# Two more tables looked up by matmul in the first turn of a DLRM tower, in place of four gathers

## The chip, the cores and the metric

The kernel runs on one core of one Trainium2 chip. The metric is the device time of one execution in microseconds; the median of three runs is given. TensorE (PE), VectorE (DVE), ScalarE (ACT), GpSimd (POOL) and SyncE (SP) each run their own instruction queue in order and wait for one another by semaphores.

## What is computed

A batch of 2048 samples has 26 ids each and a dense vector of 128 numbers. Each id picks a row of 128 fp32 numbers from its table. The 27 vectors of a sample are multiplied with one another pair by pair, and the 351 products, with the dense vector, go through three layers.

```python
e = jnp.stack([tbl_0[ids[:, 0]], ..., tbl_25[ids[:, 25]]], axis=1)   # 2048 x 26 x 128
combined = jnp.concatenate([dense[:, None, :], e], axis=1)           # 2048 x 27 x 128
inter = jnp.einsum('bfd,bgd->bfg', combined, combined)
z = jnp.concatenate([dense, inter[:, iu0, iu1]], axis=1)             # pairs f < g
h = jnp.concatenate([z, dense], axis=1)                              # 607 wide
h = jnp.maximum(h @ W_top1 + b_top1, 0.0)                            # 512
h = jnp.maximum(h @ W_top2 + b_top2, 0.0)                            # 256
y = h @ W_top3
```

Most tables have 1000 or 1250 rows. Tables 23 and 24, with which the change deals, have 1000 rows.

## The kernel before, in words

The batch is cut into 8 turns of 256 samples (`TURNS`, `SPAN`), and each turn into two halves `b` of 128. The vectors of a turn end in the tile `vecT`, with the 128 numbers of a vector on the partitions. They get there in two ways.

**Gathers.** 16 tables (`GATHER_TABLES`) are read by indirect DMAs that GpSimd issues, one for each half and table (line 304), 32 a turn and 256 in all. The rows land in `rows[b]` with a sample on each partition. TensorE transposes them in packs of four tables (`transpose`, line 352) into the banks `psG` (half 0) and `psT` (half 1), and ScalarE or VectorE moves a pack to `vecT` (`pack`, lines 721 and 542). `gathered[b][k]` counts the landed rows of pack `k`, `pack_ready` the transposed packs; from turn 1 on GpSimd waits for the latter before it overwrites `rows`.

**Look-ups.** 10 tables (`LOOKUP_TABLES`), each of 1000 rows, stay in SBUF, 8 rows to a partition. SP's queue loads the ids of 256 samples, repeated on all partitions; ScalarE spreads them to a PSUM bank (`spread_ids`, line 682; in turn 0 `spread_first_ids`, line 671, from the tile `first_ids`), VectorE compares them with the row numbers, which gives a tile of ones and zeros (`make_onehot`, line 534; there are three such tiles, `HOTS`), and TensorE multiplies it with the table, 8 blocks of rows (`look_up`). The result lies in one half of `psT`, in turn with the other half, and ScalarE moves it (`move_lookup`, line 708). To be exact and fast, a table is split into two rounded terms, `table_high` and `table_low`, and each block takes two matmuls (lines 336 and 337). The first four tables are looked up in turn 0 as raw fp32 rows (line 333, `RAW`), while ScalarE and VectorE make the split terms of all of them (`high_item`, line 690; `raw_to_bank`, line 700; `low_table`, line 559).

**The order on TensorE in a turn** (`lookups_and_packs`): seven look-ups, packs 0 and 1 of half 0, an eighth look-up, packs 2 and 3, two look-ups. Then the pair products of half 0 (`gram`, line 374; the moves of its results are at lines 729, 735 and 512), the packs of half 1, its pair products. From turn 1 on the layers of the turn before stand between these. Pair products of half 0 wait until the last packs and look-ups and the dense vectors are in `vecT` (`gram_ready_to_go`). In turn 0 the first packs wait for nothing of an earlier turn, and all packs of half 1 are moved by ScalarE.

SP's queue issues the loads in the order in which they are written: ids of the gathers, tables 0, 4, 1, the ids of look-ups 4 to 9 (768 KB; the four ahead of them come by ScalarE's queue), seven more tables of 512 KB, dense vectors, weights, then the ids of turn 1. Every queue's order is written out by hand. `w1_high` and the like are the split weights; `terms_high` and `terms_low` are the split terms of the pair products, which are first written in turn 1, when turn 0's layers begin.

Of the kernel before, what the change touches and what calls it, by code (L numbers as in the profile page):

```python
# [4 lines left out]
P = 128  # L5
D = 128
BATCH = 2048
TURNS = 8
SPAN = 2 * P
# [9 lines left out]

FIRST_IDS = [(0, 1), (1, 4), (4, LOOKUPS)]  # L20

COUPLES = -(-LOOKUPS // 2)
BANK_LOADS = [len(range(n, COUPLES, 2)) for n in range(2)]
GATHER_TABLES = [t for t in range(TABLES) if t not in LOOKUP_TABLES]
GATHERS = len(GATHER_TABLES)

# [38 lines left out]

def build(nc, dense_t, gather_ids, lookup_ids, gather_tables, lookup_tables, w_terms, w2, b2, w3, out):
    fp32, f32r, i32 = mybir.dt.float32, mybir.dt.float32r, mybir.dt.int32
# [3 lines left out]
    with ExitStack() as ctx:  # L71
# [14 lines left out]
        h1_high = sbuf("h1_high", [P, CHUNKS1, SPAN], f32r)  # L86
        h1_low = sbuf("h1_low", [P, CHUNKS1, SPAN], f32r)
        terms_high = sbuf("terms_high", [P, 2, TERMS, P], f32r)
        terms_low = sbuf("terms_low", [P, 2, TERMS, P], f32r)
# [3 lines left out]
        with ExitStack() as early:  # L93
            first_ids = sbuf("first_ids", [P, LOOKUPS, SPAN], i32, stack=early)
        gsb = sbuf("gsb", [P, VECTORS, P])
# [25 lines left out]
        psM = psum("psM", [P, 2, 512])  # L121

        idx_in = [sem(f"idx_in{n}") for n in range(2)]
        first_ids_in = [sem(f"first_ids_in{n}") for n in range(len(FIRST_IDS))]
# [52 lines left out]
        def pack_moved(turn, b, k):  # L177

            if k in V_PACKS[b]:
                each = [len(v) for v in V_PACKS]  # L180
                return vector_packs, turn * sum(each) + b * each[0] + V_PACKS[b].index(k) + 1
            each = [len(s) for s in S_PACKS]
            return scalar_packs, turn * sum(each) + b * each[0] + S_PACKS[b].index(k) + 1

        def pack_bank(b, k):
# [34 lines left out]
        def _(sp):  # L220
# [24 lines left out]
            for n in (5, 2, 6, 3, 7, 8, 9):  # L245
                load_table(sp, n)
            load_dense(0)
            sp.dma_start(idx[:, 2:, :], gather_ids[:, 2:, :]).then_inc(idx_in[1], 16)
# [4 lines left out]
            sp.dma_start(w3s[:, :], w3).then_inc(constants_in, 16)  # L253
            sp.dma_start(b2s[:, :], b2).then_inc(constants_in, 16)
            load_ids(1, 1)
            load_ids(1, 0)

# [26 lines left out]
        @block.gpsimd  # L284
        def _(pool):
            pool.memset(ident[:, :], 0.0).then_inc(ident_zeroed, 1)
            pool.iota(row_number[:, :], pattern=[[1, BLOCKS]], base=0, channel_multiplier=BLOCKS,
                      allow_small_or_imprecise_dtypes=True)\
                .then_inc(row_number_ready, 1)
            pool.wait_ge(ident_zeroed, 1)  # L290
            pool.affine_select(out=ident[:, :], in_=ident[:, :], compare_op=ALU.not_equal, fill=1.0,
                               base=0, pattern=[[-1, P]], channel_multiplier=1).then_inc(ident_ready, 1)

            pool.wait_ge(idx_in[0], 16)
            for turn in range(TURNS):
# [12 lines left out]

            pool.wait_ge(scalar_gram, 4 * TURNS)
            pool.wait_ge(vector_gram, 4 * TURNS)  # L310
            for t in POOL_TRIPLES:
                spread_triple(pool, 1, t, pool_spread_in)

        @block.tensor
        def _(pe):
            def look_up(turn, u, first=False):
# [21 lines left out]
                last.then_inc(looked_up, 1)  # L338

            def transpose(turn, b, k, first=False):  # L340
                pe.wait_ge(gathered[b][k], (turn + 1) * (16 * pack_slots(k)))

# [8 lines left out]
                for s in range(pack_slots(k)):  # L351
                    last = pe.transpose(pack_bank(b, k)[:, s * P:(s + 1) * P], rows[b][:, k * PACK + s, :], ident[:, :])  # L352
# [162 lines left out]

        def pack_places(b, k):
            n = pack_slots(k)
            return (vecT[:, b * P:(b + 1) * P, 1 + k * PACK:1 + k * PACK + n],
                    pack_bank(b, k)[:, 0:n * P].rearrange("d (s p) -> d p s", s=n))

        @block.vector
        def _(dve):
            def make_onehot(turn, u, first=False):
# [8 lines left out]
                elif not first:  # L532
# [5 lines left out]
                                  ALU.is_equal).then_inc(onehot_ready, 1)  # L538

            def pack(turn, b, k):  # L540
                dve.wait_ge(pack_ready, turn * (2 * PACKS) + b * PACKS + k + 1)
                dve.tensor_copy(*pack_places(b, k)).then_inc(vector_packs, 1)

# [67 lines left out]
            low_table(2)  # L611
            low_table(3)
            make_onehot(1, 1)

# [51 lines left out]
        def _(act):  # L666
            def spread_first_ids(q):
                if q >= 2:
# [3 lines left out]
                   .then_inc(ids_spread[q % 2], 1)  # L672

            def spread_ids(turn, q):

# [27 lines left out]
            def move_lookup(turn, u, first=False):  # L703
                act.wait_ge(looked_up, turn * LOOKUPS + u + 1)
                if u == 0 and not first:
# [13 lines left out]
            def pack(turn, b, k, moved=scalar_packs):  # L719
                act.wait_ge(pack_ready, turn * (2 * PACKS) + b * PACKS + k + 1)  # L720
                act.activation(*pack_places(b, k), ACT.Copy).then_inc(moved, 1)  # L721

# [226 lines left out]
```

## Time and profile before

| what | us |
|---|---|
| median of 3 runs | 351.18 (350.76 to 351.68) |
| the profiled execution | 350.92 |
| its span, first to last instruction | 349.1 |
| around the span | 1.8 |
| TensorE busy | 333.3 (95%) |
| VectorE busy | 264.2 (76%) |
| GpSimd busy | 245.8 (70%) |
| ScalarE busy | 196.5 (56%) |

Busy time leaves out what an engine spends on register, branch and semaphore instructions and on issuing ordinary DMAs. Matmuls overlap, so the duration of one (0.28 us for a 128x256 term) is longer than the step from one to the next (0.12). A row of TensorE that says x64 merges 64 of them; its duration runs from the first start to the last end. The chain of work that ended last consists of TensorE (41%), GpSimd (37%), issue (13%, time in which the engine waited for nothing that the profile shows) and DMA (4%). The granted clock of TensorE is 1.00 in nearly all of the span.

### The profile page before, as it was taken

The page shows a single profiled execution, that of the slowest core. Times are in us where ns is not written, and L with a number is a line of the kernel's source. Part 1 is how long each engine was busy: PE and PEld are TensorE (multiplying, and loading weights), DVE is VectorE, ACT ScalarE, POOL GpSimd, SP SyncE. Part 2 cuts the span into 40 slices and gives each one's busy share as a digit, 9 for nine tenths or more (in the row PEclk, how much of TensorE's full clock was granted, in tenths as well). Part 3 has the DMA queues.
Part 4 walks back from the last instruction along what each step waited for, and adds up shares of the span by engine and source line. Part 5 has one row for each costly group of instructions (what it writes and reads, how often), then busy time and mean ns, then how long its engine had stood idle before and what let it go on. Part 6 is the DMA issues. An engine that isn't in the chain of part 4 may idle for free.

```text
span 349.1 us, 10547 instructions
## 1 busy us (share of the span) xinstructions
PE 333.3 (95%) x4338; PEld 322.9 (92%) x4338; DVE 264.2 (76%) x221; ACT 196.5 (56%) x358; POOL 245.8 (70%) x267
## 2 busy tenths in 40 slices
PE   7998779999999999999999999999999999999986
PEld 7797779999999999999999999999899999999986
DVE  7999769996697867976698767968689666964421
ACT  4689968765347444565447544574537544473522
POOL 6777777777777777777777777777777777777020
PEclk9999989999999999999999999999999999999999
DMA  7996324352334333352333423342332523222100
GB/s 289 389 371 210 90 61 110 99 160 61 103 102 129 84 79 96 88 158 57 101 105 81 129 71 95 98 146 62 105 82 80 152 59 100 72 68 55 37 23 2
DMA packets 22509, 38.89 MB, mean 111 GB/s; under 512 B 6892, under 2 KB 11740, under 8 KB 22492
## 3 DMA queue, kind: packets, MB, share of 16 engines
q1 hardware_dynamic: 13762, 21.26, 19.2%
q0 software_dynamic: 8320, 16.83, 18.7%
q10 hardware_dynamic: 410, 0.59, 0.5%
q8 instruction: 9, 0.15, 0.2%
q14 instruction: 8, 0.07, 0.1%
HBM read 35.52 MB, written 0.01 MB: 102 GB/s over the span
## 4 chain that ended last, share of the span: by engine, by line
PE 41%; POOL 37%; issue 13%; DMA 4%; DVE 3%; ACT 1%; DVEq 0%; ACTq 0%; POOLq 0%
POOL rows L304 37%; PE psT L336 9%; PE psT L337 8%; PE psT L374 4%; PE psT L333 4%; PE psG L374 3%; DMA rows<-tbl,idx 3%; DVE onehot L534 2%; PE psM L392 2%; PE psM L397 2%; PE psM L393 2%; PE psT L352 1%; PE psG L352 1%; PE psM L408 1%; PE psM L410 1%
## 5 line engine op out<-in xcount | busy, mean ns | idle before, releaser
L304 POOL DMA_INDIRECT rows<-tbl,idx x256 | 242.9, 949 | 79.4 <-issue 75.9
L534 DVE TENSOR_TENSOR onehot<-psI,row_number 128x2048 fp32r<-128x2048 f32 x79 | 177.3, 2281 | 24.8 <-ACT psI L682 13.3
L336 PE MATMUL psT<-onehot,table_high 128*128 128x256 f32 x608 | 149.3, 287 | 2.6 <-issue 1.9
L337 PE MATMUL psT<-onehot,table_low 128*128 128x256 f32 x608 | 146.8, 283 | 0.0
L336 PEld LDWEIGHTS psT<-onehot,table_high 128*128 128x128 f32 x608 | 116.2, 191 | 4.6 <-issue 3.7
L337 PEld LDWEIGHTS psT<-onehot,table_low 128*128 128x128 f32 x608 | 116.4, 191 | 0.0
L708 ACT ACTIVATE vecT<-psT 128x256 f32<-128x256 f32 x80 | 51.0, 637 | 58.2 <-PE psT L337 51.0
L374 PE MATMUL psT<-vecT 128*59 128x54 f32 x1024 | 32.4, 224 | 2.6 <-ACT vecT L708 1.4
L374 PEld LDWEIGHTS psT<-vecT 128*59 128x59 f32 x1024 | 30.4, 139 | 4.8 <-issue 1.6
L374 PE MATMUL psG<-vecT 128*59 128x54 f32 x1024 | 30.5, 218 | 0.0
L729 ACT ACTIVATE gsb<-psT 27x432 f32<-27x432 f32 x32 | 16.7, 522 | 23.1 <-PE psT L374 19.8
L374 PEld LDWEIGHTS psG<-vecT 128*59 128x59 f32 x1024 | 29.1, 134 | 0.0
L392 PE MATMUL psM<-terms_high,w_high 128*128 128x256 f32 x112 | 28.6, 288 | 0.0
L393 PE MATMUL psM<-terms_high,w_low 128*128 128x256 f32 x112 | 27.9, 282 | 0.0
L512 DVE COPY gsb<-psT 27x432 f32<-27x432 f32 x32 | 19.4, 606 | 11.2 <-PE psT L374 7.9
L592 DVE SCALAR_TENSOR_TENSOR h_low<-psM,h_high 128x256 fp32r<-128x256 f32 x30 | 12.7, 422 | 17.6 <-ACT h_high L762 17.4
L762 ACT ACTIVATE h_high<-psM 128x256 fp32r<-128x256 f32 x30 | 11.5, 384 | 25.5 <-PE psM L397 23.3
L682 ACT ACTIVATE psI<-ids 128x512 f32<-128x512 int32 x35 | 23.4, 669 | 2.1 <-DMA ids<-lookup_ids 2.1
L729 ACT ACTIVATE gsb<-psG 27x432 f32<-27x432 f32 x32 | 16.7, 521 | 9.7 <-PE psG L374 9.5
L392 PEld LDWEIGHTS psM<-terms_high,w_high 128*128 128x128 f32 x112 | 21.3, 190 | 0.4
L721 ACT ACTIVATE vecT<-psG 128x512 f32<-128x512 f32 x32 | 21.3, 741 | 0.0
L393 PEld LDWEIGHTS psM<-terms_high,w_low 128*128 128x128 f32 x112 | 21.3, 190 | 0.0
(82 smaller groups left out, 389.9 us busy)
## 6 DMA issues: line engine op xcount, KB each, us to landing
ids<-lookup_ids SPq DMA_DIRECT2D x35, 256.0 KB
raw_table<-tbl SPq DMA_DIRECT2D x10, 512.0 KB, 10.9
rows<-tbl,idx POOLq DMA_INDIRECT x256, 2.5
raw_w<-w_terms SPq DMA_DIRECT2D x5, 256.0 KB, 15.4
terms<-dense_t SPq DMA_DIRECT2D x8, 128.0 KB
first_ids<-lookup_ids SPq DMA_DIRECT2D x1, 768.0 KB, 8.7
terms<-gsb SPq DMA_DIRECT2D x16, 39.0 KB
terms<-gsb SPq DMA_DIRECT2D x16, 36.0 KB
```

The lines of the kernel that those rows point to most:

```text
L304: pool.indirect_dma_start(out=rows[b][:, s, :], out_offset=None, in_=table, in_offset=bass.IndirectOffsetOnAxis(ap=idx[:, 2 * turn + b, s: ...
L336: pe.matmul(o, table_high[u][:, k, :], hot, start=k == 0, stop=False)
L337: last = pe.matmul(o, table_low[u][:, k, :], hot, start=False, stop=k == BLOCKS - 1)
L374: last = pe.matmul(gram_banks(r)[64 * t:64 * t + PAIR_WIDE, h, g * 2 * VECTORS:(g + 1) * 2 * VECTORS], vecT[:, at:at + 2, :].rearrange("d ...
L392: pe.matmul(o, w1_high[:, j, w], terms_high[:, :, j, :], start=j == 0, stop=False)
L393: pe.matmul(o, w1_low[:, j, w], terms_high[:, :, j, :], start=False, stop=False)
L512: return move(gsb[ROWS * b:ROWS * b + VECTORS, :, at:at + PAIRS].rearrange("f v (h g) -> f v h g", h=2), gram_banks(r)[ROWS * q:ROWS * q + ...
L534: dve.tensor_tensor(onehot[u % HOTS][:, :, :], (psM[:, 0, 0:SPAN] if first and u == 0 else psI[n][:, u % 2, :]) .unsqueeze(1).to_broadcast ...
L682: act.activation(psI[q % 2][:, 0:n, :], ids[q % 2][:, 0:n, :], ACT.Copy).then_inc(ids_spread[q % 2], 1)
L708: act.activation(vecT[:, :, 1 + GATHERS + u], psT[:, u % 2, 0:SPAN], ACT.Copy)\
L721: act.activation(*pack_places(b, k), ACT.Copy).then_inc(moved, 1)
L729: last = move_gram(lambda to, of: act.activation(to, of, ACT.Copy), b, r, q)
```

## The change

In turn 0 tables 23 and 24 (`EARLY_TABLES`) are not gathered but looked up by matmul, from raw fp32 rows in new tiles `early_table0` and `early_table1`. These lie in the SBUF place of `terms_high` and `terms_low`, which nothing uses in turn 0. The two tables become the last two of the gather order, so the last pack of each half has two vectors in place of four in turn 0, and GpSimd issues 28 gathers in that turn; later turns have all 32. Their ids come with the third load of look-up ids (1024 KB in place of 768). The two tables, 512 KB each, are loaded behind table 9. ScalarE spreads their ids to `psI[1]` behind the move of look-up 6; VectorE makes their one-hots behind that of look-up 9; TensorE multiplies behind look-up 9, ahead of the pair products of half 0; ScalarE moves the two results. The ids of turn 1's first two couples swap their places: couple 0 is loaded and spread first, and couple 1 is spread once both early one-hots are made, as it uses the same bank. VectorE makes the second one-hot of turn 1 only when both early look-ups are done, since it uses the same tile.

```diff
+EARLY_TABLES = [23, 24]
+EARLY = len(EARLY_TABLES)
+FIRST_IDS = [(0, 1), (1, 4), (4, LOOKUPS + EARLY)]
+GATHER_TABLES = [t for t in range(TABLES) if t not in LOOKUP_TABLES + EARLY_TABLES] + EARLY_TABLES
...
+        with ExitStack() as early:
+            early_table = [sbuf(f"early_table{e}", [P, BLOCKS, D], stack=early) for e in range(EARLY)]
         terms_high = sbuf("terms_high", [P, 2, TERMS, P], f32r)
...
             for n in (5, 2, 6, 3, 7, 8, 9):
                 load_table(sp, n)
+            for e in range(EARLY):
+                sp.dma_start(early_table[e][:, :, :].rearrange("p k d -> p (k d)"), early_tables[e])\
+                  .then_inc(early_in[e], 16)
...
+            load_ids(1, 0)
             load_ids(1, 1)
-            load_ids(1, 0)
...
-                    for s, table in enumerate(gather_tables):
+                    for s, table in enumerate(gather_tables if turn else gather_tables[:GATHERS - EARLY]):
...
+            def look_up_early(e):
+                pe.wait_ge(lookup_moved, LOOKUPS - 1 + e)
+                pe.wait_ge(early_in[e], 16)
+                pe.wait_ge(early_onehot_ready, e + 1)
+                for k in range(BLOCKS):
+                    last = pe.matmul(psT[:, e % 2, 0:SPAN], early_table[e][:, k, :],
+                                     onehot[(LOOKUPS + e) % HOTS][:, k, :].bitcast(fp32),
+                                     start=k == 0, stop=k == BLOCKS - 1)
+                last.then_inc(early_looked_up, 1)
...
             lookups_and_packs(0, True)
+            for e in range(EARLY):
+                look_up_early(e)
+            pe.wait_ge(early_moved, EARLY)
             gram_ready_to_go(0, 0)
...
+            def make_early_onehot(e):
+                dve.wait_ge(early_ids_spread, 1)
+                dve.wait_ge(looked_up, LOOKUPS - HOTS + e + 1)
+                dve.tensor_tensor(onehot[(LOOKUPS + e) % HOTS][:, :, :],
+                                  psI[1][:, e, :].unsqueeze(1).to_broadcast([P, BLOCKS, SPAN]),
+                                  row_number[:, :].unsqueeze(2).to_broadcast([P, BLOCKS, SPAN]),
+                                  ALU.is_equal).then_inc(early_onehot_ready, 1)
...
                 make_onehot(0, u)
+            for e in range(EARLY):
+                make_early_onehot(e)
             low_table(0)
...
             low_table(3)
+            dve.wait_ge(early_looked_up, EARLY)
             make_onehot(1, 1)
...
+            def spread_early_ids():
+                act.wait_ge(onehot_ready, 2 * (COUPLES - 1))
+                act.activation(psI[1][:, 0:EARLY, :], first_ids[:, LOOKUPS:LOOKUPS + EARLY, :], ACT.Copy)\
+                   .then_inc(early_ids_spread, 1)
...
+            def move_early_lookup(e):
+                act.wait_ge(early_looked_up, e + 1)
+                act.activation(vecT[:, :, 1 + GATHERS - EARLY + e], psT[:, e % 2, 0:SPAN], ACT.Copy)\
+                   .then_inc(early_moved, 1)
...
                     spread_first_ids(u // 2 + 2)
+                elif u % 2 == 0:
+                    spread_early_ids()
...
             move_lookup(0, MID, True)
-            spread_ids(1, 1)
             for k in range(2, PACKS):
                 pack(0, 0, k)
             move_lookup(0, MID + 1, True)
-            spread_ids(1, 0)
             move_dense(0)
             high_item(RAW - 2)
+            spread_ids(1, 0)
             move_lookup(0, MID + 2, True)
+            act.wait_ge(early_onehot_ready, EARLY)
+            spread_ids(1, 1)
             raw_to_bank(1)
+            for e in range(EARLY):
+                move_early_lookup(e)
             high_item(RAW - 1)
             gram(0, 0, 0, True)
```

## Rows read from the trace of the kernel before

**Rows 1.** The page, part 1: busy us (share of the span) xinstructions.

```profile
PE 333.3 (95%) x4338; PEld 322.9 (92%) x4338; DVE 264.2 (76%) x221; ACT 196.5 (56%) x358; POOL 245.8 (70%) x267
```

**Rows 2.** View of waits: who waited for whom, us, times, longest us.

```profile
POOL rows L304 <- issue: 75.9, 249, 0.3
```

**Rows 3.** Timeline of GpSimd, turn 0: start us, us, engine, line, operation.

```profile
5.76 0.94 POOL L304 DMA_INDIRECT rows<-tbl,idx  x1 [0.30 <-issue]
...
42.02 0.95 POOL L304 DMA_INDIRECT rows<-tbl,idx  x1 [0.30 <-issue]
```

**Rows 4.** Timeline of TensorE, turns 1, 2 and 7; in brackets idle time before.

```profile
83.00 1.03 PE L352 MATMUL psT<-ident,rows 128*128 128x128 f32 x8
...
87.74 1.94 PE L374 MATMUL psT<-vecT 128*59 128x54 f32 x64
...
92.08 0.38 PE L336 MATMUL psT<-onehot,table_high 128*128 128x256 f32 x1 [0.33 <-issue]
...
105.62 1.03 PE L352 MATMUL psG<-ident,rows 128*128 128x128 f32 x8
...
122.62 1.04 PE L352 MATMUL psT<-ident,rows 128*128 128x128 f32 x8
...
127.74 0.47 PE L374 MATMUL psT<-vecT 128*59 128x54 f32 x9
...
292.33 0.38 PE L336 MATMUL psT<-onehot,table_high 128*128 128x256 f32 x1 [0.29 <-issue]
...
322.88 1.04 PE L352 MATMUL psT<-ident,rows 128*128 128x128 f32 x8
...
328.07 0.43 PE L374 MATMUL psT<-vecT 128*59 128x54 f32 x8
```

**Rows 5.** Timeline of TensorE, turn 0 and the start of turn 1.

```profile
14.21 7.14 PE L333 MATMUL psT<-onehot,raw_table 128*128 128x256 f32 x32 [0.73 <-issue]
...
21.01 0.47 PE L336 MATMUL psT<-onehot,table_high 128*128 128x256 f32 x1
...
31.51 1.21 PE L352 MATMUL psG<-ident,rows 128*128 128x128 f32 x8 [1.09 <-ACT vecT L721]
...
37.97 1.94 PE L374 MATMUL psT<-vecT 128*59 128x54 f32 x64 [1.43 <-ACT vecT L708]
...
44.54 0.66 PE L352 MATMUL psT<-ident,rows 128*128 128x128 f32 x4 [0.77 <-DMA rows<-tbl,idx]
...
46.33 3.24 PE L374 MATMUL psT<-vecT 128*59 128x54 f32 x64 [1.14 <-ACT vecT L721]
...
51.24 0.39 PE L336 MATMUL psT<-onehot,table_high 128*128 128x256 f32 x1
...
65.67 1.04 PE L352 MATMUL psG<-ident,rows 128*128 128x128 f32 x8
```

**Rows 6.** Stretch of 2 to 30 us; at the end clock, DMA share, GB/s.

```profile
2.00:30.00 28.00, 26.39 (x156) 24.00 (x155) 26.28 (x17) 21.47 (x29) 20.56 (x22) 1.00 1.03 373
```

**Rows 7.** Timeline of ScalarE, turn 0.

```profile
12.65 1.06 ACT L690 ACTIVATE table_high<-raw_table 128x1024 fp32r<-128x1024 f32 x1 [0.74 <-DMA raw_table<-tbl]
...
24.16 0.71 ACT L671 ACTIVATE psI<-first_ids 128x512 f32<-128x512 int32 x1
...
30.63 1.31 ACT L721 ACTIVATE vecT<-psG 128x512 f32<-128x512 f32 x2
...
37.12 0.60 ACT L708 ACTIVATE vecT<-psT 128x256 f32<-128x256 f32 x1
...
44.41 1.55 ACT L721 ACTIVATE vecT<-psT 128x512 f32<-128x512 f32 x2
```

**Rows 8.** Timeline of VectorE, turn 0.

```profile
33.58 1.21 DVE L559 TENSOR_TENSOR table_low<-psM,table_high 128x1024 fp32r<-128x1024 f32 x1
```

**Rows 9.** Stretch with the lowered clock, columns as in rows 6.

```profile
45.90:49.60 3.70, 3.27 (x72) 3.27 (x74) 2.12 (x1) 1.99 (x5) 2.78 (x4) 0.55 0.24 58
```

More of the change, by code:

```diff
@@ L18 @@
 HOTS = 3
-FIRST_IDS = [(0, 1), (1, 4), (4, LOOKUPS)]
+EARLY_TABLES = [23, 24]
+EARLY = len(EARLY_TABLES)
+FIRST_IDS = [(0, 1), (1, 4), (4, LOOKUPS + EARLY)]
 COUPLES = -(-LOOKUPS // 2)
 BANK_LOADS = [len(range(n, COUPLES, 2)) for n in range(2)]
-GATHER_TABLES = [t for t in range(TABLES) if t not in LOOKUP_TABLES]
+GATHER_TABLES = [t for t in range(TABLES) if t not in LOOKUP_TABLES + EARLY_TABLES] + EARLY_TABLES
 GATHERS = len(GATHER_TABLES)
@@ L63, with build @@
 SPLIT_AT = [SPLIT_ORDER.index(n) for n in range(ITEMS)]
-def build(nc, dense_t, gather_ids, lookup_ids, gather_tables, lookup_tables, w_terms, w2, b2, w3, out):
+def build(nc, dense_t, gather_ids, lookup_ids, gather_tables, lookup_tables, early_tables, w_terms, w2, b2, w3, out):
     fp32, f32r, i32 = mybir.dt.float32, mybir.dt.float32r, mybir.dt.int32
@@ L93, in build @@
         with ExitStack() as early:
-            first_ids = sbuf("first_ids", [P, LOOKUPS, SPAN], i32, stack=early)
+            first_ids = sbuf("first_ids", [P, LOOKUPS + EARLY, SPAN], i32, stack=early)
         gsb = sbuf("gsb", [P, VECTORS, P])
@@ L121, in build @@
         psM = psum("psM", [P, 2, 512])
+        early_in = [sem(f"early_in{e}") for e in range(EARLY)]
+        early_ids_spread = sem("early_ids_spread")
+        early_onehot_ready = sem("early_onehot_ready")
+        early_looked_up = sem("early_looked_up")
+        early_moved = sem("early_moved")
         idx_in = [sem(f"idx_in{n}") for n in range(2)]
@@ L183, in pack_moved, with slots_in_turn @@
             return scalar_packs, turn * sum(each) + b * each[0] + S_PACKS[b].index(k) + 1
+        def slots_in_turn(turn, k):
+            return pack_slots(k) - (EARLY if isinstance(turn, int) and turn == 0 and k == PACKS - 1 else 0)
         def pack_bank(b, k):
@@ L338, in look_up @@
                 last.then_inc(looked_up, 1)
+            def look_up_early(e):
[7 more added lines that the diff above has]
+                last.then_inc(early_looked_up, 1)
             def transpose(turn, b, k, first=False):
-                pe.wait_ge(gathered[b][k], (turn + 1) * (16 * pack_slots(k)))
+                pe.wait_ge(gathered[b][k], turn * (16 * pack_slots(k)) + 16 * slots_in_turn(0, k))
                 if k >= 2:
@@ L350, in transpose @@
                     pe.wait_ge(vector_gram, turn * 4)
-                for s in range(pack_slots(k)):
+                for s in range(slots_in_turn(turn, k)):
                     last = pe.transpose(pack_bank(b, k)[:, s * P:(s + 1) * P], rows[b][:, k * PACK + s, :], ident[:, :])
@@ L514, in move_gram, with pack_places @@
                         .rearrange("f h (g w) -> f w h g", w=2 * VECTORS)[:, y:y + VECTORS, :, :])
-        def pack_places(b, k):
-            n = pack_slots(k)
+        def pack_places(b, k, n):
             return (vecT[:, b * P:(b + 1) * P, 1 + k * PACK:1 + k * PACK + n],
@@ L538, in make_onehot @@
                                   ALU.is_equal).then_inc(onehot_ready, 1)
+            def make_early_onehot(e):
[5 more added lines that the diff above has]
+                                  ALU.is_equal).then_inc(early_onehot_ready, 1)
             def pack(turn, b, k):
                 dve.wait_ge(pack_ready, turn * (2 * PACKS) + b * PACKS + k + 1)
-                dve.tensor_copy(*pack_places(b, k)).then_inc(vector_packs, 1)
+                dve.tensor_copy(*pack_places(b, k, slots_in_turn(turn, k))).then_inc(vector_packs, 1)
             def gram(turn, b, r, first=False):
@@ L720, in pack @@
                 act.wait_ge(pack_ready, turn * (2 * PACKS) + b * PACKS + k + 1)
-                act.activation(*pack_places(b, k), ACT.Copy).then_inc(moved, 1)
+                act.activation(*pack_places(b, k, slots_in_turn(turn, k)), ACT.Copy).then_inc(moved, 1)
             def gram(turn, b, r, first=False):
@@ L936 @@
           give("gather_ids", ids[:, GATHER_TABLES].reshape(2 * TURNS, P, GATHERS).transpose(1, 0, 2)),
-          give("lookup_ids", np.repeat(ids[:, LOOKUP_TABLES].reshape(TURNS, 1, SPAN, LOOKUPS).transpose(0, 1, 3, 2),
-                                      P, axis=1)),
+          give("lookup_ids", np.repeat(ids[:, LOOKUP_TABLES + EARLY_TABLES]
+                                       .reshape(TURNS, 1, SPAN, LOOKUPS + EARLY).transpose(0, 1, 3, 2), P, axis=1)),
           [give(f"tbl_{t}", inputs[f"tbl_{t}"]) for t in GATHER_TABLES],
           [give(f"tbl_{t}", on_partitions(t)) for t in LOOKUP_TABLES],
+          [give(f"early_tbl_{t}", on_partitions(t)) for t in EARLY_TABLES],
           give("w_terms", w_terms),
```

## The prediction, made before the result was known

> **What bounds the kernel now.** I read the page first. TensorE and GpSimd are both busy over the whole span [rows 1], but busy shares cannot say which sets the pace, so the view of waits came next. GpSimd lost 75.9 us in 249 pieces of 0.3 us to "issue" and next to nothing else [rows 2]: it never stands still except between its own gathers. Its timeline in the first turn shows the pitch: from the 3rd gather (5.76) to the 32nd (42.02) is 36.26 us for 29 steps, 1.25 us a gather [rows 3]. A turn has 32 gathers, 40.0 us, and the turns on TensorE are just that long: turn 2 begins at 92.08 and turn 7 at 292.33, 40.05 us each [rows 4].
>
> So GpSimd sets the pace, but the question that decides this change is by how much. In the second half of each turn TensorE transposes four packs of rows and then starts the pair products. In turn 1 no gather is late, and that stretch takes 4.74 us (83.00 to 87.74). In turn 2 it takes 5.12 (122.62 to 127.74), in turn 7 it takes 5.19 (322.88 to 328.07) [rows 4]; between lies a wait for gathered rows ahead of the fourth pack, as the one at 44.54 in turn 0 [rows 5]. The four turns between, read in the same way, took 5.24, 5.20, 5.18 and 5.23. Less 4.74 each, the six turns lose 0.38, 0.50, 0.46, 0.44, 0.49 and 0.45 us: **2.7 us in all**. That is everything TensorE now loses to GpSimd from turn 1 on. The reader is to see that the two engines are nearly tied: TensorE by itself would need 40.05 - 0.45 = 39.6 us a turn against 40.0.
>
> **What the change takes from GpSimd.** Four gathers of 1.25 us go: GpSimd is 5.0 us ahead from turn 1 on. Of that at most 2.7 us can reach the end, since TensorE waited for no more. In turn 0 the last half's fourth pack also waited 0.77 us for its rows [rows 5]; that wait goes too (below).
>
> **What it puts on TensorE.** All in turn 0, whose TensorE rows are [rows 5].
>
> 1. Two raw fp32 look-ups. The second stretch of raw look-ups runs from 14.21 to 21.01, where the first split look-up starts: 6.80 us for two. The new ones are the same instructions on the same shapes: **+6.8**. They stand after the last look-up and ahead of the first pair products, on the path.
> 2. The first load of look-up ids on SP's queue grows from 768 to 1024 KB, ahead of tables 5, 2, 6, 3. The DMA engines are full there: share 1.03, 373 GB/s from 2 to 30 us [rows 6]. 262 KB by that is 0.70 us. ScalarE waited for table 5 until 12.65 [rows 7], and TensorE stood 0.73 us before 14.21, when the third look-up began. Behind them VectorE is full to 34.7 (the remainder of table 0 at 33.58 follows the one-hots with no wait [rows 8]), so nothing absorbs it: **+0.7**; 0 if the loads overlap otherwise. The two new tables of 512 KB come behind table 9 and land well before 37 us.
> 3. ScalarE spreads the new ids ahead of the first pack: one more activation of 0.6 us (24.16 to 24.78) in a queue that is full up to the pack at 30.63 [rows 7]. TensorE waited for this pack until 31.51. Two of the four transposes of the last pack are left out, 0.1 us back: **+0.5** (bounds 0 and 0.6).
> 4. The wait before the pair products. TensorE stood 1.43 us before those at 37.97, as ScalarE came to the move of the last look-up only at 37.12, over 0.5 us late [rows 5, 7]. With 6.8 us of look-ups between, ScalarE has its other work done: the move (0.6) and the hand-over on both sides, 0.9 us. **-0.5** (bounds -0.6 and +0.3).
> 5. The new one-hots, two of 2.2 us on VectorE, follow the last one of turn 0, which ends at 33.6. With item 2 they are ready at about 36.5 and 38.8; TensorE wants them at 37.5 and 40.9. Hidden by 1.0 us. The remainder of table 0, the one-hot of turn 1 and the copies behind it move 4.4 us later on VectorE, but the pair products that they stood beside move 7.5: hidden. If that cover were gone, the first one-hot would cost 1 us.
> 6. The second half. Its rows are there long before (the 28th gather is issued by 38 us, the transposes come near 49). Before, the fourth pack was transposed at 44.54, where its buffer would have allowed 43.75, and its move on ScalarE ended 45.96. ScalarE takes up the two packs at 44.41 anyway [rows 7]; now the fourth pack is half as wide and waits for nothing: **-0.5** (bounds -0.3 and -1.1).
>
> Turn 1 starts, in place of 51.24, 6.8 + 0.7 + 0.5 - 0.5 - 0.5 = 7.0 us later, at 58.2. GpSimd starts it 5.0 us earlier, so from there TensorE has 12 us of rows in hand, uses 0.45 of them a turn, and never waits for rows again. That gives back 2.7. Sum: 7.0 - 2.7 = **+4.3 us**. The last turn and the tail hang on TensorE and move with it. The swapped id loads of turn 1 (first the one that is wanted first) and the later spread cost nothing: both spreads stand inside the 6.8 us in which ScalarE now waits for TensorE.
>
> On item 2 the Trainium skill (DMA: Bandwidth & Descriptors, section Queues, rings and completion order) says that each DMA engine takes the descriptors of one queue in ring order; by it the whole 0.7 falls on the tables behind, without it down to 0, and the sum would be 4.3 or 3.6. No row here shows the order by itself.
>
> **The clock.** The granted clock fell to half (1.2 GHz) about 45.9, after the stretch of transposes and waits, and stayed there to 49.6 (mean 0.55 [rows 9]). The first pair products at 46.33 took 3.24 us for what took 1.94 at 37.97 [rows 5]: 1.3 us. After the change the same stretch is 0.5 us shorter. I keep the fall, as the stretch is of the same kind; both ends, 0 and -1.3, stay in the range.
>
> The profiled execution took 350.92 us (span 349.1, 1.8 around it); the sum gives 355.2 for such a one. The median of the runs shown, 351.18, is 0.3 above it; I say **355.3**.
>
> **Rivals.**
> - *A, forecast (0.47)*: TensorE is the bound, clock falls as before: 355.3, own range 354.3 to 356.5.
> - *B (0.23)*: as A, but the half clock does not come back, as more dense work precedes and the gaps are shorter: 355.3 - 1.3 = 354.0.
> - *C (0.08)*: part of the shift is not paid (loads not delayed, ids' spread hidden, turn 1's own stalls vanish). Turn 1 has such stalls: its first look-ups take longer than those of later turns, 14.43 us (51.24 to 65.67) against 13.54 (92.08 to 105.62) for seven, 0.9 us [rows 4, 5]. Sum 7.0 - 1.3 (clock) - 0.7 - 0.5 - 0.9 - 2.7 = +0.9: 352.1, no change. It speaks against it that VectorE's and ScalarE's order before turn 1 is the same and moves with TensorE.
> - *D, faster (0.08)*: GpSimd alone is the bound and TensorE's added work goes into its waits of turn 0. Then all 5.0 us come through: 346.2. It decides if turn 1 starts less than 2.7 us later on TensorE; all waits of TensorE from 28 to 46.4 add up to 5.2 us, so 6.8 us could fit in only if the look-ups stood inside those waits. They stand behind, in a queue that runs in order. Against it also: the gathers never stopped for anything, so TensorE was never more than a few tenths from setting the pace.
> - *E (0.14)*: something more is late, most likely the first early one-hot or the early table on a full queue, which holds TensorE for 1 to 2 us: 356.5 to 357.5. For it: the order of work changed on three engines, and the id spread of turn 1 now waits for the early one-hots. Against: each of these has about 1 us or more in hand in the sum above.
>
> The range from 352.8 to 357.0 holds A, B and most of E. A measurement of this kernel tells about 0.3%, 1.05 us, from no change. Faster 0.08, within 0.09, slower 0.83.
>
> **What the profile after would show.** GpSimd's first gather of turn 1 at about 38.3 in place of 43.27. Raw look-ups on TensorE from about 37.5 to 44.3. Pair products of turn 0 at 45.5, turn 1 at 58.2, then turns of 39.6 us with no wait for gathered rows; from turn 2 on GpSimd issues without waiting too and ends its gathers at 317.5. The chain that ended last is then TensorE with hardly any gather in it. The prediction is wrong if turn 1 on TensorE starts less than 3 us later, or if the later turns stay at 40.05 (then something else than GpSimd paced them, and the loss would be 7).

## The result

| | median us | range, executions |
|---|---|---|
| before | 350.76 | 350.4 to 351.68, 5 |
| changed | 353.82 | 353.6 to 355.42, 5 |
| ratio | 1.0098 | 95% interval 1.0085 to 1.0111 |

The changed kernel is 1.0% slower. 355.3 was forecast with a range of 352.8 to 357.0. The profiled execution of the changed kernel took 353.6 us with a span of 351.8, against 350.92 and 349.1 before: 2.7 us more.

### The profile page after: what moved, and what is told of

It reads as the page before. It is cut to its first block, busy times and chain, and to the rows that moved or that the text cites. A ratio compares the mean times of both kernels' runs of the same rounds, so it can differ in the third digit from the quotient of the medians.

```text
span 351.8 us, 10625 instructions
## 1 busy us (share of the span) xinstructions
PE 337.8 (96%) x4366; PEld 328.2 (93%) x4366; DVE 268.5 (76%) x223; ACT 197.0 (56%) x361; POOL 243.5 (69%) x263
## 4 chain that ended last, share of the span: by engine, by line
PE 87%; DVE 5%; ACT 4%; issue 2%; POOL 1%; DMA 1%; POOLq 0%; DVEq 0%; ACTq 0%
PE psT L354 18%; PE psT L355 17%; PE psT L404 9%; PE psG L404 8%; PE psM L422 4%; PE psT L351 4%; PE psM L427 4%; PE psM L423 4%; PE psT L382 4%; DVE onehot L566 4%; PE psG L382 3%; PE psM L438 2%; PE psM L439 2%; PE psM L440 2%; PE psT L364 2%
## 5 line engine op out<-in xcount | busy, mean ns | idle before, releaser
L404 PEld LDWEIGHTS psT<-vecT 128*59 128x59 f32 x1024 | 29.1, 134 | 4.5 <-ACT vecT L777 1.6
L404 PE MATMUL psT<-vecT 128*59 128x54 f32 x1024 | 31.1, 219 | 2.1 <-ACT vecT L777 1.4
L777 ACT ACTIVATE vecT<-psG 128x512 f32<-128x512 f32 (+1 forms) x32 | 20.9, 726 | 0.0
```

The lines of the kernel that those rows point to most:

```text
L404: last = pe.matmul(gram_banks(r)[64 * t:64 * t + PAIR_WIDE, h, g * 2 * VECTORS:(g + 1) * 2 * VECTORS], vecT[:, at:at + 2, :].rearrange("d ...
L777: act.activation(*pack_places(b, k, slots_in_turn(turn, k)), ACT.Copy).then_inc(moved, 1)
```

## The profile after

The page of the changed kernel: busy time, and the chain of work that ended last. GpSimd had 37% of that chain before; now it has 1% and TensorE 87%.

```profile
PE 337.8 (96%) x4366; PEld 328.2 (93%) x4366; DVE 268.5 (76%) x223; ACT 197.0 (56%) x361; POOL 243.5 (69%) x263
...
PE 87%; DVE 5%; ACT 4%; issue 2%; POOL 1%; DMA 1%; POOLq 0%; DVEq 0%; ACTq 0%
```

The timeline of TensorE in turn 0 and at the start of turn 1 (start us, duration, engine, line; in brackets the idle time before). These rows answer to [rows 5].

```profile
15.25 7.14 PE L351 MATMUL psT<-onehot,raw_table 128*128 128x256 f32 x32 [1.76 <-issue]
...
33.02 0.98 PE L382 MATMUL psG<-ident,rows 128*128 128x128 f32 x6 [1.67 <-ACT vecT L777]
...
37.68 7.07 PE L364 MATMUL psT<-onehot,early_table 128*128 128x256 f32 x32
...
45.43 1.94 PE L404 MATMUL psT<-vecT 128*59 128x54 f32 x64 [0.69 <-ACT vecT L764]
...
47.20 1.90 PE L404 MATMUL psG<-vecT 128*59 128x54 f32 x64
...
52.97 1.94 PE L404 MATMUL psT<-vecT 128*59 128x54 f32 x64 [1.38 <-ACT vecT L777]
...
54.96 1.94 PE L404 MATMUL psG<-vecT 128*59 128x54 f32 x64
...
56.98 0.38 PE L354 MATMUL psT<-onehot,table_high 128*128 128x256 f32 x1
```

The third look-up starts at 15.25 instead of 14.21. Two raw look-ups stand from 37.68 to 44.75 (the row at 37.68). The pair products of half 0 start at 45.43 (37.97 before), those of half 1 at 52.97 (46.33), turn 1 at 56.98 (51.24): 5.74 us later. The products at 52.97 take 1.94 us, not 3.24: the clock did not fall in this execution. The wait for gathered rows that stood at 44.54 is gone, and the one of 1.43 us before the products is down to 0.69.

The same engine in later turns, the rows that answer to [rows 4]: the first transposes of half 1, its pair products and the starts of turns.

```profile
88.72 1.04 PE L382 MATMUL psT<-ident,rows 128*128 128x128 f32 x8
...
93.42 1.94 PE L404 MATMUL psT<-vecT 128*59 128x54 f32 x64
...
97.83 0.38 PE L354 MATMUL psT<-onehot,table_high 128*128 128x256 f32 x1 [0.41 <-issue]
...
128.37 1.04 PE L382 MATMUL psT<-ident,rows 128*128 128x128 f32 x8
...
133.07 1.94 PE L404 MATMUL psT<-vecT 128*59 128x54 f32 x64
...
295.70 0.38 PE L354 MATMUL psT<-onehot,table_high 128*128 128x256 f32 x1 [0.29 <-issue]
...
326.26 1.04 PE L382 MATMUL psT<-ident,rows 128*128 128x128 f32 x8
...
330.95 1.94 PE L404 MATMUL psT<-vecT 128*59 128x54 f32 x64
```

From transposes to products it is now 4.70 us in turn 1 and 4.70 in turn 2 (5.12 before); in turn 7 it is 4.69 (326.26 to 330.95), against 5.19. Turns 2 to 6 take (295.70 - 97.83) / 5 = 39.57 us, against 40.05. Turn 1, in which no rows were late before, takes 40.85, against 40.84. So 5.74 us of lateness at the start of turn 1 are 3.37 at the start of turn 7 and 2.88 at its last products. Another 0.2 us goes in the tail, and 2.7 are left at the end.

GpSimd in the changed kernel. The first row is the 29th gather, the first of turn 1 (43.27 before); the last one is the last gather, which started at 322.71 before.

```profile
38.25 0.95 POOL L322 DMA_INDIRECT rows<-tbl,idx  x1 [0.30 <-issue]
...
77.30 0.94 POOL L322 DMA_INDIRECT rows<-tbl,idx  x1 [0.30 <-issue]
78.55 1.72 POOL L322 DMA_INDIRECT rows<-tbl,idx  x1 [0.30 <-issue]
...
153.12 1.16 POOL L322 DMA_INDIRECT rows<-tbl,idx  x1 [0.30 <-issue]
...
319.22 0.94 POOL L322 DMA_INDIRECT rows<-tbl,idx  x1 [0.30 <-issue]
```

Five us ahead at the start of turn 1, GpSimd is only 3.5 ahead at the end. Its waits are the same, but some gathers take longer: 1.72 us for the one at 78.55 and 1.16 at 153.12, where 0.94 is usual (the one at 77.30). The last section says more on this. It cost nothing here, as TensorE was later still.

## The experiments

Nine kernels were run, in three groups; those of a group ran on one chip together with the kernel before. Medians of before in these groups: 350.47, 351.10, 350.73. Expectations of times are from the changed kernel's 353.6 and before's 350.4 or so. In each, "mean clock" is TensorE's granted clock over an execution. 0.995 answers to one stretch of half clock (1.2 GHz) like that of [rows 9]: 3.70 us at 0.55 in a span of 349.1. 1.0 or 0.999 is called full clock. The changed kernel was not run again in these groups, so each ratio is to the kernel before of the same group.

### One block of the early look-ups

The early look-ups leave out seven blocks of eight, so rows of tables 23 and 24 in those blocks are missing from turn 0.

```diff
-                for k in range(BLOCKS):
-                    last = pe.matmul(psT[:, e % 2, 0:SPAN], early_table[e][:, k, :], ...,
-                                     start=k == 0, stop=k == BLOCKS - 1)
+                last = pe.matmul(psT[:, e % 2, 0:SPAN], early_table[e][:, 0, :],
+                                 onehot[(LOOKUPS + e) % HOTS][:, 0, :].bitcast(fp32), start=True, stop=True)
```

> The changed kernel, with each of the two early look-ups cut to its first block of eight (one matmul in place of eight; the rows of tables 23 and 24 that lie in the other blocks are left out of turn 0). Theory 1 (TensorE sets the pace, every us it gains in turn 0 reaches the end): TensorE has 14 x 0.43 = 6.0 us less, but ScalarE then comes next: its copy of raw table 1 waits for VectorE until 41.1 and stands ahead of the two moves, so the pair products start at about 42.5 in place of 45.4 and the end comes 3.0 us earlier: about 350.6 beside 353.6. Turns stay at 39.6 us with no wait for rows. Theory 2 (the loss lies elsewhere, in the loads or in the reordered id loads): no change, 353.6. Theory 3 (GpSimd, which is now 5 us ahead, sets the pace again as soon as TensorE is relieved): turns go back to 40.05 us.

Measured: median 352.89 (350.6 to 353.88, 10 executions), ratio 1.0068 (1.0050 to 1.0086). TensorE of its profiled execution (351.41 us, mean clock 0.994):

```profile
38.97 0.67 PE L363 MATMUL psT<-onehot,early_table 128*128 128x256 f32 x2 [0.78 <-ACT vecT L757]
...
42.02 3.15 PE L402 MATMUL psT<-vecT 128*59 128x54 f32 x62 [2.39 <-ACT vecT L762]
...
54.84 0.38 PE L354 MATMUL psT<-onehot,table_high 128*128 128x256 f32 x1
...
95.68 0.38 PE L354 MATMUL psT<-onehot,table_high 128*128 128x256 f32 x1 [0.37 <-issue]
...
293.51 0.38 PE L354 MATMUL psT<-onehot,table_high 128*128 128x256 f32 x1 [0.29 <-issue]
```

The products start at 42.02, 3.4 us earlier than with full look-ups (3.0 expected), behind a wait of 2.39 us for the move that stands behind ScalarE's copy of a raw table. Turns remain at (293.51 - 95.68) / 5 = 39.57 us. That is theory 1, and no row speaks for 2 or 3. But the time did not fall by 3.0: these products took 3.15 us at half clock, 1.2 more than at 45.43, so turn 1 starts 2.1 us earlier. In the one execution at full clock the time was 350.6, as expected. In the seven at a mean clock of 0.989 or 0.99 it was 352.7 to 353.9. What the missing matmuls gave was in part lost again to the clock.

### All gathers kept beside the look-ups

```diff
-                    for s, table in enumerate(gather_tables if turn else gather_tables[:GATHERS - EARLY]):
+                    for s, table in enumerate(gather_tables):
...
-                pe.wait_ge(gathered[b][k], turn * (16 * pack_slots(k)) + 16 * slots_in_turn(0, k))
+                pe.wait_ge(gathered[b][k], (turn + 1) * (16 * pack_slots(k)))
```

> The changed kernel, but GpSimd issues all 32 gathers in turn 0; the rows of tables 23 and 24 land in their places, TensorE does not transpose them. Theory 1 (once the look-ups stand on TensorE, the 5.0 us of GpSimd are worth nothing): TensorE enters turn 1 at 57.0, 5.7 us later than before the change, and needs only 2.7 us of lead over the rows; so no wait for rows comes back and the time is that of the changed kernel, 353.6 within 0.3. Turns of 39.6 us. Theory 2 (the left out gathers carry what the change gains): 2.7 us to 5.0 us slower, 356.3 to 358.6, turns of 40.05 us with waits for rows.

Measured: 353.61 us (353.55 to 353.7, 4 executions), ratio 1.0091 (1.0076 to 1.0105). The changed kernel's executions at full clock have 353.6 to 353.82. Its TensorE and its last gather:

```profile
56.84 0.38 PE L354 MATMUL psT<-onehot,table_high 128*128 128x256 f32 x1
...
97.62 0.38 PE L354 MATMUL psT<-onehot,table_high 128*128 128x256 f32 x1 [0.33 <-issue]
...
295.66 0.38 PE L354 MATMUL psT<-onehot,table_high 128*128 128x256 f32 x1 [0.28 <-issue]
```

```profile
324.18 0.94 POOL L322 DMA_INDIRECT rows<-tbl,idx  x1 [0.30 <-issue]
```

This is theory 1. GpSimd ends 5.0 us later than in the changed kernel (324.18 against 319.22), and TensorE runs the same turns of 39.6 us with no wait for rows. The four gathers that the change leaves out are worth nothing once the look-ups are there.

### One early table

```diff
-EARLY_TABLES = [23, 24]
+EARLY_TABLES = [24]
```

> The changed kernel with only table 24 looked up early; table 23 is gathered in turn 0 as well, 30 gathers there. Theory 1: TensorE has one raw look-up less, 3.4 us, and the load of ids is 128 KB shorter, 0.3 us; the last pack has three vectors, 0.1 back. GpSimd is 2.5 us ahead instead of 5.0 and TensorE enters turn 1 2.1 us later than before the change: 4.6 us of lead, over the 2.7 that are wanted, so no wait for rows. 353.6 - 3.6 = 350.0, 0.7 below the kernel before. Theory 2 (GpSimd's relief counts one for one): half of it is gone, 2.5 us against 3.6 gained, 352.5.

Measured: 350.54 us (349.54 to 351.96, 12 executions), ratio 1.0009 (0.9993 to 1.0024); its profiled span is 348.7, 3.1 below the changed kernel's. On TensorE turn 1 starts at 53.64, 3.34 earlier:

```profile
53.64 0.38 PE L354 MATMUL psT<-onehot,table_high 128*128 128x256 f32 x1
```

At full clock the median of seven executions is 350.22 (350.0 expected), in the five executions at 0.995 it is 351.87. Theory 1, and the sum for one table comes out even with the kernel before.

### Ids of the early tables loaded and spread later

```diff
-FIRST_IDS = [(0, 1), (1, 4), (4, LOOKUPS + EARLY)]
+FIRST_IDS = [(0, 1), (1, 4), (4, LOOKUPS), (LOOKUPS, LOOKUPS + EARLY)]
...
             for n in (5, 2, 6, 3, 7, 8, 9):
                 load_table(sp, n)
+            load_first_ids(sp, 3)
...
             def spread_early_ids():
+                act.wait_ge(first_ids_in[3], 16)
...
-                elif u % 2 == 0:
-                    spread_early_ids()
...
             move_lookup(0, MID, True)
+            spread_early_ids()
             for k in range(2, PACKS):
```

> The changed kernel with the ids of the early tables in a load of their own behind table 9, and spread on ScalarE behind the move of look-up 7 instead of ahead of the first packs. Theory 1: the tables land when they did before the change (third look-up at 14.2 in place of 15.25) and the first packs are moved 0.6 us sooner: the pair products come 1.0 + 0.6 = 1.6 us earlier, 352.0 in place of 353.6, if the early one-hots are still in time. Theory 2 (the loads' delay is hidden behind VectorE's chain): 0 to 0.6 us.

Measured: 352.59 us (352.18 to 354.1, 6 executions), ratio 1.0068 (1.0051 to 1.0086); span 350.3, 1.5 below the changed kernel's. On TensorE the third look-up starts at 14.31, and turn 1 at 55.56, 1.4 earlier:

```profile
14.31 0.89 PE L352 MATMUL psT<-onehot,raw_table 128*128 128x256 f32 x3 [0.71 <-issue]
...
55.56 0.38 PE L355 MATMUL psT<-onehot,table_high 128*128 128x256 f32 x1
```

This is theory 1, with 1.4 of the 1.6 us at the start of turn 1. It shows what the load and the spread cost in the change: 1.4 us there, and 1.25 us in the medians at full clock (352.41 against 353.66).

### One early table, late ids

The two edits above together.

> One early table (24) and its ids loaded behind table 9 and spread behind look-up 7: the edits of the one-table and of the late-ids kernel together. Theory 1: the two add up, as both move TensorE's start of turn 1: 56.98 - 3.34 (one table, measured) - 1.42 (late ids, measured) = 52.2 us, 1.0 later than before the change, with GpSimd 2.5 us ahead, so the lead over the rows, 3.5, covers the 2.7 that are wanted. 353.7 - 3.4 - 1.2 = 349.0 in executions where the clock does not fall in turn 0, 350.5 where it does; some 0.3% below the kernel before. Theory 2 (rows come late again): the gain stops at GpSimd's bound, 350.4 - 2.5 = 347.9, and waits for rows show; it is not reached.

Measured: 349.88 us (348.8 to 352.5, 12 executions), **ratio 0.9965 (0.9947 to 0.9984)**: it is 0.35% faster than the kernel before, and the changed kernel is 1.0% slower than that. At full clock the median is 349.1 (349.0 expected). TensorE:

```profile
36.73 3.61 PE L365 MATMUL psT<-onehot,early_table 128*128 128x256 f32 x16
...
52.60 0.38 PE L355 MATMUL psT<-onehot,table_high 128*128 128x256 f32 x1
...
93.39 0.38 PE L355 MATMUL psT<-onehot,table_high 128*128 128x256 f32 x1 [0.33 <-issue]
...
291.17 0.38 PE L355 MATMUL psT<-onehot,table_high 128*128 128x256 f32 x1 [0.29 <-issue]
```

Turn 1 starts at 52.60 (52.2 expected), 1.4 later than in [rows 5], and turns take (291.17 - 93.39) / 5 = 39.56 us. No wait for rows. One look-up costs TensorE 3.4 us; part of it and of the half clock go into waits that stood there before, and the waits for rows in six turns are gone.

### Extra matmuls in the kernel before

```diff
             lookups_and_packs(0, True)
+            pe.wait_ge(lookup_moved, LOOKUPS - 1)
+            for n in range(BLOCKS):
+                pe.matmul(psT[:, 0, 0:SPAN], ident[:, :], ident[:, :].unsqueeze(1).to_broadcast([P, 2, P]),
+                          start=True, stop=True)
             gram_ready_to_go(0, 0)
```

> The kernel before the change, with eight extra fp32 matmuls of 128x256 on TensorE behind the last look-up of turn 0, as long as one raw look-up, 3.4 us; their result is not used and all 32 gathers stay. Theory 1 (before the change TensorE has 2.7 us in hand over turns 2 to 7, and up to 1.3 more where the clock does not fall in turn 0): turn 1 begins 2.9 to 3.4 us later, turns shrink to 39.6 us until the lead is used up, and of the 3.4 us only 0 to 0.7 reach the end: 350.4 to 351.1. Theory 2 (TensorE's added work counts in full): +3.4, 353.8. Theory 3 (GpSimd's bound has room for any of it): exactly no change.

Measured: 351.53 us (351.27 to 352.21, 11 executions), ratio 1.0008 (0.9999 to 1.0017), 0.4 us more than before. TensorE in the profiled execution (span 349.9, mean clock 0.999):

```profile
36.52 3.62 PE L444 MATMUL psT<-ident 128*128 128x256 f32 x16
...
40.07 1.94 PE L374 MATMUL psT<-vecT 128*59 128x54 f32 x64
...
51.78 0.39 PE L336 MATMUL psT<-onehot,table_high 128*128 128x256 f32 x1
...
92.77 0.38 PE L336 MATMUL psT<-onehot,table_high 128*128 128x256 f32 x1 [0.33 <-issue]
...
125.67 0.65 PE L352 MATMUL psT<-ident,rows 128*128 128x128 f32 x4 [0.18 <-DMA rows<-tbl,idx]
...
293.04 0.38 PE L336 MATMUL psT<-onehot,table_high 128*128 128x256 f32 x1 [0.29 <-issue]
```

The 3.6 us of matmuls at 36.52 fill the wait of 1.43 us before the products, and with the clock up, and with no wait for rows in turn 0 any more, turn 1 starts only 0.5 later than in [rows 5]. Waits for rows stay in all of turns 2 to 7 (125.67 is the first), and turns take (293.04 - 92.77) / 5 = 40.05 us. Turn 1 was expected 2.9 to 3.4 later and the turns shorter at first: there theory 1 was off, as it left out that the matmuls fill a wait and that this execution kept its clock. The end is as it says: 3.4 us put on TensorE in turn 0 disappear in waits but for 0.4. Of what reached the end in the profiled execution, GpSimd's own rows show most: its last gather starts at 323.44, 0.7 later than the 322.71 of the kernel before, and one gather at 73.37 took 1.74 us. Theory 2 falls. Twice as much, in the changed kernel, does not fit.

### The larger load of ids in the kernel before

```diff
-FIRST_IDS = [(0, 1), (1, 4), (4, LOOKUPS)]
+EXTRA = [23, 24]
+FIRST_IDS = [(0, 1), (1, 4), (4, LOOKUPS + len(EXTRA))]
...
```

> The kernel before the change, with the third load of look-up ids 1024 KB instead of 768, the two further tables' ids in it unused. It measures the load's part by itself. Theory 1: the third look-up starts at 15.2 in place of 14.2 and turn 1 of TensorE about 0.9 us later, but the end does not move (GpSimd sets it): 350.4 within 0.3. Theory 2: the 1.0 us reaches the end, 351.4.

Measured: 351.47 us (350.76 to 352.6, 12 executions), ratio 1.0007 (0.9997 to 1.0017). TensorE at full clock:

```profile
15.46 7.14 PE L334 MATMUL psT<-onehot,raw_table 128*128 128x256 f32 x32 [1.82 <-issue]
...
39.05 1.94 PE L375 MATMUL psT<-vecT 128*59 128x54 f32 x64 [1.43 <-ACT vecT L709]
...
50.88 0.38 PE L337 MATMUL psT<-onehot,table_high 128*128 128x256 f32 x1
...
85.91 0.65 PE L353 MATMUL psT<-ident,rows 128*128 128x128 f32 x4 [1.10 <-DMA rows<-tbl,idx]
```

Its GpSimd, one long gather of turn 1 and the last gather:

```profile
72.47 1.72 POOL L305 DMA_INDIRECT rows<-tbl,idx  x1 [0.30 <-issue]
...
323.56 0.94 POOL L305 DMA_INDIRECT rows<-tbl,idx  x1 [0.30 <-issue]
```

The third look-up starts at 15.46, 1.25 later than in [rows 5], the products of half 0 at 39.05, 1.1 later. Turn 1 starts at 50.88, not later than at 51.24, since the half clock of [rows 9] is missing here. By the medians 0.4 us reach the end (0 to 0.6 by the interval), among the executions at full clock 0.6 (351.71 against 351.12). This lies between the two theories, and the rows say which way it came in the profiled execution. The last gather starts at 323.56, 0.85 later than in the kernel before. Two gathers of turn 1 make that up: they took 1.37 and 1.72 us, where the two longest of turn 1 took 1.16 and 1.09 before. So the end still goes by GpSimd, as theory 1 has it, and GpSimd itself was later. The run also shows the kernel before at full clock: now even turn 1 waits 1.10 us for rows (85.91). So where the clock stays up, TensorE before the change has more in hand than the 2.7 us.

### Matmuls in a gap of TensorE

Added to the kernel with one early table and late ids, and to the changed kernel. The place is ahead of the last pack of half 1 in turn 0, where TensorE waits for ScalarE anyway.

```diff
+                if fill:
+                    for n in range(3):
+                        pe.matmul(pack_bank(b, k)[:, 0:P], ident[:, :], ident[:, :], start=True, stop=True)
                 for s in range(slots_in_turn(turn, k)):
...
-                transpose(0, 1, k)
+                transpose(0, 1, k, fill=k == PACKS - 1)
```

> The kernel with one early table and late ids, with three fp32 matmuls of 128x128 on TensorE (0.2 us each) ahead of the last pack's transposes of half 1 in turn 0; their result is overwritten. They stand in a stretch in which TensorE would wait for ScalarE anyway. Theory 1 (the clock falls in some executions because TensorE has little to do between the pair products of the two halves, and the 1.3 us of half clock counts in full once TensorE sets the pace): fewer executions with a mean clock of 0.995 than 6 in 12, median towards 349.1. Theory 2 (0.6 us of matmuls are too little to keep the clock up, or the fall has another cause): about half the executions still at 0.995, median as before, and up to 0.3 us more.

Measured: 349.35 us (349.07 to 349.98, 6 executions, all at full clock), ratio 0.9965 (0.9953 to 0.9977).

> The changed kernel with the same three matmuls in the same place. Theory 1: executions at a clock of 0.995, 2 in 5 of the changed kernel and about 1.5 us longer there, become rarer; median 353.7 to 353.9. Theory 2: still 2 in 5 of them, median up to 354.

Measured: 356.17 us (354.44 to 358.08, 5 executions, four of them at 0.99 to 0.995), ratio 1.0170 (1.0146 to 1.0194). The profiled span is 352.6, 0.8 above the changed kernel's, of which 0.7 is a longer wait in the tail, 1.66 us for the last high terms against 0.97.

The first agrees with theory 1, the second goes against it: the same matmuls in the same gap, and the clock fell more often, not less. Six and five executions are few, and how often the clock falls goes by the chip as well: the kernel before had a mean clock of 0.995 in 15 of 29 executions in the second group, but in 3 of 23 in the first and 2 of 10 in the third. The first and third ran on the same chip, the second on another. The 6 of 12 of the kernel with one early table and late ids are from the second group and the 0 of 6 here from the third, so the first run does not show that the matmuls kept the clock up. What decides whether the clock falls is not settled.

## Why the prediction was right, point by point

**GpSimd paces, by 2.7 us.** Right. The gathers' end moved ahead, and TensorE's turns went from 40.05 to 39.57 (39.6 forecast), giving back 2.38 us over turns 2 to 6 and 0.49 in turn 7, 2.87 together. One figure was off: the gathers were to end at 317.5, and the last one starts at 319.22, as some took longer; this cost nothing. The kernel with all gathers kept shows that the rest of the 5.0 us is worth nothing. Two further runs on the kernel before (extra matmuls, larger load) show TensorE's slack from the other side.

**The look-ups, +6.8.** Right: [rows 5] against the row at 37.68, and taking one of the two away moved turn 1 by 3.34. That run also loads 128 KB of ids less, but its third look-up starts at 15.17, only 0.08 sooner, so the 3.34 are nearly all the look-up's.

**The load, +0.7, and the spread, +0.5.** The load's term was too small, and does not go by the bytes, as 128 KB less gave only that 0.08: table 5 came 0.9 us later (ScalarE's row below, 13.57 against 12.65 in [rows 7]) and the third look-up started 1.04 later, 1.25 in the run with the load alone. The spread's was right: the packs at 33.02 are 1.51 later than at 31.51, 1.04 of it the load, 0.47 the spread. From there the two missing transposes gave 0.2 back. Together 1.2 was forecast and 1.3 measured at the look-up behind the packs; the run with late ids gave 1.4 back at the products. Table 5's 0.9 stands above the 0.7 of its queue's extra bytes; where the rest comes from is open. The Trainium skill (DMA: Bandwidth & Descriptors, Queues, rings and completion order) says that each DMA engine takes the descriptors of one queue in ring order. By that rule all of the extra bytes delay the tables behind them. The late-ids run, where the ids stand behind table 9 and the third look-up is back at 14.31, agrees.

```profile
13.57 1.06 ACT L741 ACTIVATE table_high<-raw_table 128x1024 fp32r<-128x1024 f32 x1 [1.07 <-DMA raw_table<-tbl]
```

**The wait before the products, -0.5.** Measured -0.7 (0.69 left at 45.43 of 1.43). Sum to the products: +7.46, forecast +7.5. That the sum is so close is in part luck, as the load's term was 0.3 too small and the waits gave 0.2 more back.

**The early one-hots, hidden.** Right: VectorE makes both from 34.50 to 38.98 (36.5 and 38.8 forecast), and TensorE starts at 37.68 with no wait for them.

**The second half, -0.5.** Measured -0.8: from products to products 7.54 us against 8.36.

**The clock.** This was the step that missed, in the profiled execution and in three of five. I kept the fall as likeliest; case B, at 354.0 with a chance of 0.23, is what the median shows (353.82). In the other two executions the mean clock is 0.995 and the time 354.95 and 355.42, which is case A (355.3). So one kernel has it in some executions and not in others. Of the 1.3 us that its absence gave, 0.4 went to two waits that half clock had hidden. The second part of the products starts 1.99 us behind the first (52.97 to 54.96; 1.77 from 45.43 to 47.20), as ScalarE must first have moved the products of half 0. And turn 1 starts 2.02 us behind that, against 1.83 before (49.41 to 51.24), as VectorE's one-hot (53.19 to 55.47) now holds up its copy of the products; in the kernel before, that one-hot was done by 48.02. The prediction had it move by 4.4 us and be hidden, but it moved by 7.45: the remainders of tables ahead of it wait for ScalarE's copies, and these for TensorE. The timeline of VectorE in the changed kernel:

```profile
53.19 2.28 DVE L566 TENSOR_TENSOR onehot<-psI,row_number 128x2048 fp32r<-128x2048 f32 x1
...
55.51 1.23 DVE L545 COPY gsb<-psT 27x432 f32<-27x432 f32 x2
```

**What the clock's fall is worth.** The prediction took the fall as part of the sum on both sides. In the kernel before it costs nothing: in the first group, three executions at 0.995 have a median of 350.37 and twenty at full clock one of 350.51; in the second, fifteen have 351.05 and fourteen 351.12. In the kernel with one early table it costs 1.65 us (351.87 against 350.22), in the changed one 1.5 (355.19 in the mean of two against 353.66), with one table and late ids 1.1 (five at 0.995 with 350.18 against 349.12). No run sets the clock; these are executions sorted by it. The waits for rows hide the half clock before the change: with the clock up, turn 1 waits 1.10 us for rows in the run with the larger load, and with the clock down, in the profiled kernel before, it has none. After the change nothing hides it. It is a further sign that the pace has gone from GpSimd to TensorE.

**The sum.** 5.74 at turn 1 instead of 7.0. The sum of case B, 7.0 less 1.3 for the clock, gives 5.7, again with misses that cancel: the second half gave 0.3 more back, the clock 0.4 less. Then 2.87 given back (2.7 forecast) and 0.2 in the tail: 2.7 us. The forecast had the mechanism, and its range held the result; its single figure of 355.3 was 1.5 us too high, since it kept the fall of the clock.

**The other rivals.** Turn 1 has the same length as before (40.85 against 40.84), so no stalls of its own vanished (C). Turn 1 starts 5.74 us later and not under 2.7 (D). No wait for the early one-hots or tables shows on TensorE ahead of 37.68 (E).

## What to carry to other kernels

When two engines are nearly tied, read how long the one waits for the other in each repeat and add it up: that sum, here 2.7 us (and up to 1.1 more in turn 1 in an execution at full clock), is about all that relief of the leading engine can bring, and work moved to the other engine must cost less. Size the move by it: two look-ups at 3.4 us lost 3 us, one look-up with its loads placed behind what is urgent won 1.2. And lateness in one stretch can be free in one kernel and count in full in its successor, so compare executions at the same clock.

## What the runs showed of the hardware beyond that

**Gathers beside VectorE.** Some gathers take longer when they start while VectorE runs a subtraction with both inputs in SBUF. In the changed kernel, timeline of VectorE:

```profile
77.05 1.28 DVE L614 TENSOR_TENSOR w_low<-psM,w_high 128x512 fp32r<-128x512 f32 x2
78.24 1.21 DVE L618 TENSOR_TENSOR w_low<-raw_w,w_high 128x1024 fp32r<-128x1024 f32 x1
...
152.78 1.29 DVE L627 TENSOR_TENSOR terms_low<-terms,terms_high 128x512 fp32r<-128x512 f32 x2
```

The first row has one input in PSUM (`psM`), the other two have both in SBUF. The gather at 77.30 started 0.25 us into the first and took 0.94. The one at 78.55 started 0.3 us into the second and took 1.72, and the one at 153.12 took 1.16 and ended 0.2 after the third. Five more, at 74.49, 193.32, 232.23, 272.43 and 311.36, took 1.17 to 1.31 us; each started while the subtraction that writes `terms_low` ran. In the kernel before, turn 3's subtractions began at 147.46, just behind a gather's start at 147.43, and it took 0.95: there the gather came first. The subtraction took 1.29 there, as elsewhere. Over the page a gather takes 955 ns in the mean against 949 before, 1.5 us for 252, which is what GpSimd lost of its 5.0 us. The Trainium skill (SBUF — State Buffer, Who interferes with whom) says that a VectorE instruction with two SBUF inputs contends with a GpSimd instruction that reads SBUF, and that the order of issue decides who waits. The rows agree for the gathers, which read their ids from the SBUF tile `idx`: 1.72 and 1.16 us in place of 0.94. No run here took the overlap away on purpose, so it is argued from the rows and not shown.

**Half clock after a lull.** In the run with one block a wait of 2.39 us on TensorE stands ahead of products at half clock:

```profile
41.50:45.50 4.00, 3.48 (x81) 3.48 (x82) 2.60 (x3) 1.54 (x4) 3.01 (x4) 0.59 0.46 154
...
45.50:48.00 2.50, 2.49 (x62) 2.19 (x58) 1.65 (x3) 2.15 (x4) 1.89 (x2) 1.00 0.19 52
```

The clock (third number from the end) is 0.59 and then 1.00. Nine of ten executions of that kernel had a mean clock of 0.995 or less, seven of them about 0.99, which answers to more than one such stretch, against 2 of 5 of the changed kernel. On the same chip the kernel before had 3 of 23. So the clock fell more often where TensorE had less to do ahead of the products; how it is decided stays open.
